# Writing a pattern's row indices earlier, and waiting for scatter-adds and output halves later, in an attention and mixture-of-experts kernel

## Chip, cores and metric

The kernel runs on one core of one Trainium2 chip, as one program in one launch. The metric is the device time of an execution in microseconds (us), the median of the runs shown. Shorter is better.

## What is computed

The input x has 4 batches of 512 tokens with 256 features. The result is x plus two branches that both read the layer-normed x: an attention with low-rank queries and keys (16 heads, causal), and a mixture of 64 experts with the best 8 for each token, in which an expert takes its first 64 tokens and no more. Cut to what matters here:

```python
attn = where(causal, (q_full @ k_full.T) * scale, -inf)
out_a = (softmax(attn) @ v).reshape(B, S, H * V_HEAD) @ w_o

slot_expert, slot_token = topk_idx.reshape(-1), repeat(arange(T), K)
dest = where(pos < CAP, slot_expert * CAP + pos, E * CAP)
buf = zeros((E * CAP + 1, h)).at[dest].set(xf[slot_token])        # gather the rows of each expert
hmid = silu(xb @ w_gate) * (xb @ w_up)
yb = hmid @ w_down
out_m = zeros((T, h)).at[slot_token].add(yb[dest] * topk_w)       # scatter-add them back
x + out_a + out_m
```

## The kernel before

The program is written engine by engine: each engine has one function with its instructions in the order in which it runs them, and engines wait for one another on semaphores (`wait_ge`). An instruction that waits holds back all that stands behind it on its engine.

**Stages.** First come norms, routing and projections (up to about 205 us of the profiled execution). Then the attention core and the experts run interleaved (to about 529 us). At last the attention result goes through the output projection and is added to x and to the experts' sums (to the end).

**The interleaved stage.** The attention is cut into 128 units: a batch, a tile of 32 queries of all 16 heads, numbered t from 0 to 15, and half of the heads. A unit g needs 32 (t + 1) keys. For each, TensorE (PE) makes the scores (`scores`, L1150), VectorE (DVE) the negated row maximum (`row_max`, L934), ScalarE (ACT) the exponentials (`exps`, L651), DVE the reciprocal of the sums (`recip`, L940), GpSimd (POOL) the scaling by it (`norm`, L459; for the four largest tiles DVE takes one of the two halves, L945), PE the transposes (`probs_t`, L1180), DVE and ACT their copies out of PSUM (`pt_out`, L951 and L659), PE the product with the values for two units (`values`, L1191), ACT and DVE the result as a high and a low half (`o_high`, L664, and `o_low`, L957). Scores of unit g are written over those of unit g - 2, so `scores(g)` waits for `exps` of g - 2.

Beside them run the 64 experts in 32 pairs. Pattern p, of 32, holds units 4p to 4p + 3 and expert pair p. The order of the tiles gives batch 0 (patterns 0 to 7) the tiles 12 to 15, 0 to 3, 8 to 11 and 4 to 7, two to a pattern, and each later batch (8 patterns each) a large tile with a small one: 15 and 0, 14 and 1, and so on to 8 and 7.

**An expert pair.** Its steps are f = 0 to 3 of `experts`: PE transposes the gathered rows (L1204), multiplies by gate and up weights (L1211), DVE works out silu(gate) * up in four instructions (L970, L972, L974, L976) from the exponential that ACT gives (L674), PE transposes that (L1216) and multiplies by the down weights (L1221), and DVE scales the result by the slots' weights into Y (L980). Y has two buffers, as have the gathered rows XB.

**Gather and scatter-add.** POOL issues both, as indirect DMAs. `fetch` (L449) gathers the rows of pair p + 1; it stands between `norm(g + 2)` and `norm(g + 3)` in POOL's order. `add_rows` (L466) adds Y of pair p - 1 to the sums in memory, behind `norm(g + 3)`; it waits for the scatter-add before it to have landed. The row numbers that both use are written by one small DVE instruction, `indices` (L904), into one of four slots; it signals `s_no`. The gathered rows' landing also releases, on SyncE's queue (SP), the loads of the slots' weights (`slot_weights`, L344), and behind them stand the loads of expert weights for pair p + 4 (`load_weights`, L349).

**Around the change.** DVE's `experts(g)` with f = 0 is called in the middle of a pattern, between `o_low(2p - 1)` and `row_max(g + 4)`. There DVE waits for the scatter-adds of pairs up to p - 2 (`s_add`), which frees a Y buffer, and then writes the indices of pair p + 1. At the end, PE waits for all 64 low halves (`s_olo`, L1281) before the output projection (`project_out`, L1270), which makes 16 tiles of 128 tokens in 24 matmuls each, in four PSUM banks: tile j waits for DVE to have read tile j - 4. DVE adds each to the sums (`finish`, L1029), which POOL has made from x and two arrays of expert sums (`base`, L510 and L512) that SP loads (L396, L398), once the last scatter-add has landed (L391), and SP stores it (L402).

Of the kernel before, what the change touches and what calls it, by code (L numbers as in the profile page):

```python
# [43 lines left out]
NT = S // QT  # L44
# [4 lines left out]
UNITS = B * NT * 2  # L49
# [10 lines left out]
PAIRS = E // 2  # L60
# [25 lines left out]
def mla_moe_kernel(nc, h, w_q_a, g_q_a, w_q_b, w_kv_a, g_kv_a, w_kv_b, w_o, router_w, w_gate, w_up,  # L86
# [7 lines left out]
    with ExitStack() as ctx:  # L94
# [3 lines left out]
        def sem(name):  # L98
            return ctx.enter_context(nc.semaphore(name))
# [114 lines left out]
        for _ in range(4):  # L214
# [40 lines left out]
        s_pv, s_ohi, s_olo = sem("s_pv"), sem("s_ohi"), sem("s_olo")  # L255
# [4 lines left out]
        s_f, s_xbt, s_eg, s_hd, s_hm, s_hmt, s_y, s_add = (  # L260
            sem(n) for n in ("s_f", "s_xbt", "s_eg", "s_hd", "s_hm", "s_hmt", "s_y", "s_add"))
# [6 lines left out]
        def unit(g):  # L268
            b, v, c = g // (2 * NT), g // 2 % NT, g % 2
            return b, TORDER[b][v], c  # L270

        def keys(t):
            return QT * (t + 1)
# [11 lines left out]
        def after(eng, semaphore, value):  # L285

            if not isinstance(value, int) or value > 0:
                eng.wait_ge(semaphore, value)

        def one(i):  # L290
            return bass.ds(i, 1)
# [125 lines left out]
        def _(pool):  # L417
# [35 lines left out]
            def norm(g):  # L453

                _, t, _ = unit(g)
                pool.wait_ge(s_rin, g + 1)
                for s in range(1 if t in DVE_NORM else 2):
                    x = PR[g % 4][:, s, 0:keys(t)]
                    pool.tensor_scalar(x, x, rinv[:, g % 4, s:s + 1], 1.0, ALU.mult, ALU.mult).then_inc(s_nrm[s], 1)  # L459
# [60 lines left out]
        def _(act):  # L520
# [134 lines left out]
            def pt_out(g):  # L655
                _, t, c = unit(g)
                n = blocks(t) * P
                act.wait_ge(s_pt[1], g + 1)
                act.activation(PT[:, c, 1, 0:n], bank[:, 5, 0:n], ACT.Copy).then_inc(s_pte[1], 1)  # L659
# [57 lines left out]
        def _(dve):  # L717
# [182 lines left out]
            def indices(q, p):  # L900


                after(dve, s_add, (p - 3) * 16)
                dve.tensor_tensor(idx[:, 2 * q:2 * q + 2], ROWNO[:, one(p)].broadcast_to([P, 2]),  # L904
                                  cst[:, C_OFF:C_OFF + 2], ALU.add).then_inc(s_no, 1)
# [24 lines left out]
            def row_max(g):  # L930
                _, t, _ = unit(g)
                dve.wait_ge(s_sc, g + 1)
                x = 2 * (g % 2)
                dve.tensor_reduce(nmax[:, g % 4, :], bank[:, x:x + 2, 0:keys(t)], AX.X, ALU.max, negate=True)\  # L934
                    .then_inc(s_max, 1)

            def recip(g):
                _, t, _ = unit(g)
                dve.wait_ge(s_exp, g + 1)
                dve.reciprocal(rinv[:, g % 4, :], sums[:, g % 4, :]).then_inc(s_rin, 1)  # L940
                if t in DVE_NORM:

                    x = PR[g % 4][:, 1, 0:keys(t)]
                    dve.wait_ge(s_rin, g + 1)
                    dve.tensor_scalar(x, x, rinv[:, g % 4, 1:2], None, ALU.mult).then_inc(s_nrmv, 1)  # L945

            def pt_out(g):
                _, t, c = unit(g)
                n = blocks(t) * P
                dve.wait_ge(s_pt[0], g + 1)  # L950
                dve.tensor_copy(PT[:, c, 0, 0:n], bank[:, 4, 0:n]).then_inc(s_pte[0], 1)  # L951

            def o_low(v):
                b, t, _ = unit(2 * v)
                dve.wait_ge(s_ohi, v + 1)
                o = [OUTS[:, b // 2, t // 4, b % 2, l, :, t % 4 * QT:(t % 4 + 1) * QT] for l in range(2)]
                dve.tensor_tensor(o[1], heads(bank[:, 6, 0:2 * P], HP), o[0], ALU.subtract).then_inc(s_olo, 1)  # L957

            def experts(g):
                p, f = g // 4, g % 4  # L960
                q = p % 4
                if f == 0:

                    after(dve, s_add, p * 16 - 16)
                    if 0 < p < PAIRS - 1:
                        indices((q + 1) % 4, p + 1)
                if f == 1:

                    dve.wait_ge(s_eg, p + 1)
                    dve.tensor_scalar(D1, EG, 1.0, None, ALU.add).then_inc(s_hd, 1)  # L970
                    dve.wait_ge(s_hd, p * 3 + 1)
                    dve.reciprocal(RG, D1).then_inc(s_hd, 1)  # L972
                    dve.wait_ge(s_hd, p * 3 + 2)
                    dve.tensor_tensor(GR, bank[:, 7, 0:F], RG, ALU.mult).then_inc(s_hd, 1)  # L974
                    dve.wait_ge(s_hd, p * 3 + 3)
                    dve.tensor_tensor(HM, bank[:, 7, F:2 * F], GR, ALU.mult).then_inc(s_hm, 1)  # L976
                if f == 3:
                    dve.wait_ge(s_f, g + 1)
                    dve.wait_ge(s_wc[q % 2], p // 2 * 32 + 32)
                    dve.tensor_scalar(Y[q % 2], bank[:, 7, 0:H], WCOL[q % 2], None, ALU.mult).then_inc(s_y, 1)  # L980

# [14 lines left out]

            for p in range(PAIRS):
                g, more = 4 * p, p + 1 < PAIRS
                recip(g + 2)
                row_max(g + 3)  # L1000
                pt_out(g + 1)
                if p > 0:
                    o_low(2 * p - 1)
                experts(g)
                if more:
                    row_max(g + 4)
                recip(g + 3)
                experts(g + 1)
                pt_out(g + 2)
                o_low(2 * p)  # L1010
                if more:
                    row_max(g + 5)
                pt_out(g + 3)
                if more:
                    recip(g + 4)
                    row_max(g + 6)
                experts(g + 3)
                if more:
                    recip(g + 5)
                    pt_out(g + 4)  # L1020
# [18 lines left out]
        def _(pe):  # L1039
# [208 lines left out]
            for p in range(PAIRS):  # L1248
                g, more = 4 * p, p + 1 < PAIRS
# [20 lines left out]
            def project_out(b, n):  # L1270

                after(pe, s_o, b * 4 + n - 3)
                for hp in range(HP):
                    o = [OUTS[:, b // 2, n, b % 2, l, hp, :] for l in range(2)]
                    for k, (x, w) in enumerate(((0, 0), (0, 1), (1, 0))):
                        ins = pe.matmul(bank[:, n, 0:H], o[x], WVO[:, w, hp, :], start=(hp == 0 and k == 0),
                                        stop=(hp == HP - 1 and k == 2))
                ins.then_inc(s_fin, 1)

            pe.wait_ge(s_exp, UNITS)  # L1280
            pe.wait_ge(s_olo, UNITS // 2)  # L1281
            for b in range(B):
                for n in range(4):
                    project_out(b, n)

# [28 lines left out]
```

## Time and profile before

| | |
|---|---|
| median of 3 runs | 581.58 us (581.37 to 582.69) |
| the profiled execution | 581.47 us |
| its span | 579.6 us |
| PE busy | 531.7 us, 92% of the span, 4010 matmuls |
| DVE busy | 418.7 us, 72%, 1114 instructions |
| ACT busy | 350.2 us, 60%, 1059 instructions |
| POOL busy | 324.9 us, 56%, 461 instructions |
| mean granted TensorE clock | 0.953 of full speed |

The profile shows one execution on the core. The span runs from its first to its last instruction; the execution's own time is 1.87 us longer. Busy time of an engine leaves out register, branch and semaphore instructions. Where an engine sat idle, the trace names what ended the idle time, the releaser. Matmuls overlap each other in the engine, so each one's duration is longer than the distance to the next, and the spans on POOL are rough.

### The profile page before, as it was taken

How to read it: one execution, taken by the hardware profiler on the slowest of the kernel's cores; microseconds unless marked ns; L12 is line 12 of the kernel's file. 1: busy time of each engine (PE TensorE's matmuls, PEld its weight loads, DVE VectorE, ACT ScalarE, POOL GpSimd, SP SyncE). 2: the span in 40 equal slices, each digit the busy share in tenths (PEclk: the TensorE clock that was granted, in tenths of full speed). 3: DMA queues.
4: the chain of work that ended last, by engine and by line, in shares of the span. 5: the costliest groups of instructions: out<-in, count | busy, mean ns of one | idle time of the engine just before them, and what ended most of it. 6: DMA issues, size and time to landing. Idle time of an engine off the chain costs nothing.

```text
span 579.6 us, 12483 instructions
## 1 busy us (share of the span) xinstructions
PE 531.7 (92%) x4010; PEld 360.6 (62%) x4010; DVE 418.7 (72%) x1114; ACT 350.2 (60%) x1059; POOL 324.9 (56%) x461
## 2 busy tenths in 40 slices
PE   2979998998989889899999999999999999998994
PEld 1645553555555456677666777666676666776883
DVE  5657754988899778777878887888788887873111
ACT  2765643656566666777766777667776777772000
POOL 0023014888788834676755676655766566663653
PEclk9995557999999999999999999999999999999998
DMA  8995634000000130543434434343434434322764
GB/s 276 222 377 182 119 77 118 2 2 0 1 0 1 3 104 12 121 101 79 111 76 82 103 79 107 74 102 73 90 96 84 102 75 102 84 31 39 231 210 123
DMA packets 76009, 56.11 MB, mean 97 GB/s; under 512 B 28592, under 2 KB 74544, under 8 KB 75696
## 3 DMA queue, kind: packets, MB, share of 16 engines
q1 hardware_dynamic: 68816, 45.51, 28.4%
q0 software_dynamic: 6144, 9.44, 9.8%
q8 instruction: 32, 0.52, 0.4%
q10 hardware_dynamic: 992, 0.43, 0.3%
q14 instruction: 25, 0.20, 0.1%
HBM read 38.86 MB, written 13.34 MB: 90 GB/s over the span
## 4 chain that ended last, share of the span: by engine, by line
PE 45%; DVE 8%; POOL 8%; issue 6%; DMA 2%; ACT 1%; POOLq 0%; SPq 0%; DVEq 0%; ACTq 0%
PE psum L1180 13%; PE psum L1191 10%; PE psum L1159 5%; PE psum L1161 5%; PE psum L1160 5%; PE psum L1211 4%; DVE small L934 3%; POOL work L459 3%; POOL work L510 2%; POOL work L512 2%; PE psum L1221 2%; PE psum L1163 1%; PE psum L1204 1%; DVE queries L868 1%; DVE work L951 1%
## 5 line engine op out<-in xcount | busy, mean ns | idle before, releaser
L459 POOL TENSOR_SCALAR work<-work,small 128x32 f32<-128x32 f32 (+15 forms) x224 | 111.8, 519 | 65.2 <-DVE small L940 63.3
L651 ACT ACTIVATE work<-psum,small 128x512 f32<-128x512 f32 (+3 forms) x256 | 131.8, 525 | 11.7 <-DVE small L934 10.6
L934 DVE TENSOR_REDUCE small<-psum 128x2 f32<-128x832 f32 (+15 forms) x128 | 92.3, 721 | 35.7 <-PE psum L1163 34.6
L1180 PE MATMUL psum<-constants,work 128*128 128x128 f32 x640 | 96.7, 281 | 5.9 <-POOL work L459 4.1
L1180 PEld LDWEIGHTS psum<-constants,work 128*128 128x128 f32 x640 | 69.0, 141 | 35.4 <-issue 17.9
L1127 PE MATMUL psum<-work 128*128 128x512 f16 x320 | 81.6, 389 | 3.5 <-issue 3.5
L1191 PE MATMUL psum<-work,values 128*64 128x256 f32 x640 | 80.8, 381 | 2.5 <-DVE work L951 1.9
L659 ACT ACTIVATE work<-psum 128x512 f32<-128x512 f32 (+3 forms) x128 | 56.0, 437 | 37.8 <-PE psum L1180 37.5
L951 DVE COPY work<-psum 128x512 f32<-128x512 f32 (+3 forms) x128 | 61.9, 484 | 16.9 <-PE psum L1180 15.7
L1159 PE MATMUL psum<-keys_t,queries 128*128 128x448 f16 (+15 forms) x256 | 69.9, 279 | 1.4 <-DVE queries L868 1.4
L1161 PE MATMUL psum<-keys_t,queries 128*128 128x448 f16 (+15 forms) x256 | 69.9, 279 | 0.0
L1160 PE MATMUL psum<-keys_t,queries 128*128 128x448 f16 (+15 forms) x256 | 69.9, 279 | 0.0
L624 ACT ACTIVATE work<-psum 128x512 f32<-128x512 f32 x64 | 38.4, 600 | 41.7 <-DVE work L860 40.2
L1191 PEld LDWEIGHTS psum<-work,values 128*64 128x64 f32 x640 | 44.9, 137 | 26.8 <-DVE work L951 9.7
L476 POOL TENSOR_TENSOR work<-work,constants 128x256 f32<-128x256 f32 x64 | 46.6, 729 | 25.4 <-ACT work L624 25.2
L466 POOL DMA_INDIRECT moe_sums<-work,indices x32 | 51.7, 1614 | 8.6 <-issue 5.6
L868 DVE TENSOR_TENSOR queries<-psum,queries 128x512 f16<-128x512 f32 (+1 forms) x64 | 43.7, 683 | 12.2 <-ACT queries L629 12.1
L651 ACT ACTIVATION_READ_ACCUMULATOR work<-psum,small 128x1 f32 x256 | 52.1, 203 | 0.0
L1127 PEld LDWEIGHTS psum<-work 128*128 128x128 f16 (+1 forms) x320 | 31.8, 100 | 30.3 <-issue 7.7
L1163 PE MATMUL psum<-causal_mask,identity_bf 128*128 128x32 bf16 (+3 forms) x256 | 49.3, 199 | 0.0
L478 POOL TENSOR_TENSOR work<-work 128x256 f32<-128x256 f32 x64 | 46.5, 726 | 5.0
L1134 PE MATMUL psum<-constants,work 128*128 128x128 f32 x256 | 39.3, 276 | 8.8 <-POOL work L478 8.6
(140 smaller groups left out, 937.2 us busy)
## 6 DMA issues: line engine op xcount, KB each, us to landing
work<-in_L_ffn_w_gate_dram SPq DMA_DIRECT2D x32, 192.0 KB, 2.7
work<-in_L_ffn_w_up_dram SPq DMA_DIRECT2D x32, 192.0 KB, 2.9
work<-in_L_ffn_w_down_dram SPq DMA_DIRECT2D x32, 192.0 KB, 3.4
moe_sums<-queries SPq DMA_DIRECT2D x1, 4224.0 KB, 16.8
work<-moe_sums SPq DMA_DIRECT2D x32, 128.0 KB, 2.4
queries<-in_L_attn_h_dram SPq DMA_DIRECT2D x4, 512.0 KB, 8.9
queries<-in_L_attn_w_o_dram SPq DMA_DIRECT2D x1, 2048.0 KB, 26.2
token_rows<-work SPq DMA_DIRECT2D x1, 2048.0 KB, 21.6
```

Of the source, the lines that this page charges most:

```text
L459: pool.tensor_scalar(x, x, rinv[:, g % 4, s:s + 1], 1.0, ALU.mult, ALU.mult).then_inc(s_nrm[s], 1)
L651: ins = act.activation(PR[g % 4][:, s, 0:n], bank[:, 2 * (g % 2) + s, 0:n], ACT.Exp, bias=nmax[:, g % 4, s:s + 1], accum_out=sums[:, g % 4 ...
L659: act.activation(PT[:, c, 1, 0:n], bank[:, 5, 0:n], ACT.Copy).then_inc(s_pte[1], 1)
L934: dve.tensor_reduce(nmax[:, g % 4, :], bank[:, x:x + 2, 0:keys(t)], AX.X, ALU.max, negate=True)\
L951: dve.tensor_copy(PT[:, c, 0, 0:n], bank[:, 4, 0:n]).then_inc(s_pte[0], 1)
L1127: ins = pe.matmul(bank[:, n, :], x, w[c], start=(k == 0), stop=(k == 4))
L1159: pe.matmul(o[:, 0:nk], q[0], k[0], start=True, stop=False)
L1160: pe.matmul(o[:, 0:nk], q[0], k[1], start=False, stop=False)
L1161: pe.matmul(o[:, 0:nk], q[1], k[0], start=False, stop=True)
L1163: ins = pe.matmul(o[:, nk - QT:n], identb[:, :], maskb[:, 0:n - nk + QT], start=False, stop=True, skip_group_check=True)
L1180: ins = pe.transpose(bank[:, 4 + s, k * P:(k + 1) * P], PR[g % 4][:, s, k * P:(k + 1) * P], ident)
L1191: ins = pe.matmul(bank[64 * s:64 * s + 64, 6, 0:2 * P], V[:, b * QB + k, :], PT[:, :, s, k * P:(k + 1) * P], start=(k == 0), stop=(k == bl ...
```

## The change

Three edits. The write of the next pair's row indices moves from the middle of a pattern to its start on DVE. DVE's wait for scatter-adds moves from there to the scaling of the experts' result (f = 3). PE waits for the low halves by batch: for 16, 32, 48 and 64 of them before the four tiles of each batch, where it waited for 64 before the first.

```diff
@@ DVE, experts(g) @@
-                if f == 0:
-
-                    after(dve, s_add, p * 16 - 16)
-                    if 0 < p < PAIRS - 1:
-                        indices((q + 1) % 4, p + 1)
...
                 if f == 3:
                     dve.wait_ge(s_f, g + 1)
+                    after(dve, s_add, p * 16 - 16)
                     dve.wait_ge(s_wc[q % 2], p // 2 * 32 + 32)
@@ DVE, the loop over patterns @@
                 g, more = 4 * p, p + 1 < PAIRS
+                if 0 < p < PAIRS - 1:
+                    indices((p + 1) % 4, p + 1)
                 recip(g + 2)
                 row_max(g + 3)
                 pt_out(g + 1)
                 if p > 0:
                     o_low(2 * p - 1)
-                experts(g)
                 if more:
                     row_max(g + 4)
@@ PE, the output projection @@
             pe.wait_ge(s_exp, UNITS)
-            pe.wait_ge(s_olo, UNITS // 2)
             for b in range(B):
+                pe.wait_ge(s_olo, NT * (b + 1))
                 for n in range(4):
                     project_out(b, n)
```

`indices` keeps its own wait, for the scatter-adds of the pairs up to p - 3, the last of which used the slot before.

DVE's order from the end of pattern 7 to the middle of pattern 8, before the change (names in brackets are the semaphores waited for):

```order
L934 TENSOR_REDUCE small<-psum 128x2 [waits s_sc]
L980 TENSOR_SCALAR work<-psum,slot_weights 128x256 [waits s_wc1,s_f]
L940 RECIPROCAL small<-small 128x2 [waits s_exp]
L945 TENSOR_SCALAR work<-work,small 128x512 [waits s_rin]
L951 COPY work<-psum 128x512 [waits s_pt0]
L940 RECIPROCAL small<-small 128x2 [waits s_exp]
L934 TENSOR_REDUCE small<-psum 128x2 [waits s_sc]
L951 COPY work<-psum 128x512 [waits s_pt0]
L957 TENSOR_TENSOR queries<-psum,queries 128x8x32 [waits s_ohi]
L904 TENSOR_TENSOR indices<-slot_rows,constants 128x2 [waits s_add]
L934 TENSOR_REDUCE small<-psum 128x2 [waits s_sc]
```

and with the change (lines 970 to 980 are 965 to 976 now):

```order
L934 TENSOR_REDUCE small<-psum 128x2 [waits s_sc]
L976 TENSOR_SCALAR work<-psum,slot_weights 128x256 [waits s_wc1,s_add,s_f]
L940 RECIPROCAL small<-small 128x2 [waits s_exp]
L945 TENSOR_SCALAR work<-work,small 128x512 [waits s_rin]
L951 COPY work<-psum 128x512 [waits s_pt0]
L904 TENSOR_TENSOR indices<-slot_rows,constants 128x2 [waits s_add]
L940 RECIPROCAL small<-small 128x2 [waits s_exp]
L934 TENSOR_REDUCE small<-psum 128x2 [waits s_sc]
L951 COPY work<-psum 128x512 [waits s_pt0]
L957 TENSOR_TENSOR queries<-psum,queries 128x8x32 [waits s_ohi]
L934 TENSOR_REDUCE small<-psum 128x2 [waits s_sc]
```

The index write has moved ahead of a reciprocal, a row maximum, a copy and a low half; the scaling of the experts' result has a third semaphore to wait for. No other instruction of DVE has moved.

PE's order where the interleaved stage meets the output projection, before:

```order
L1221 MATMUL psum<-work 64x256
L1191 MATMUL psum<-work,values 64x256 [waits s_olo,s_pte1,s_pte0]
L1191 MATMUL psum<-work,values 64x256 x3
L1276 MATMUL psum<-w_values_out,queries 128x256 [waits s_olo,s_exp]
L1276 MATMUL psum<-w_values_out,queries 128x256 x95
L1276 MATMUL psum<-w_values_out,queries 128x256 [waits s_o]
```

and with the change:

```order
L1218 MATMUL psum<-work 64x256
L1188 MATMUL psum<-work,values 64x256 [waits s_olo,s_pte1,s_pte0]
L1188 MATMUL psum<-work,values 64x256 x3
L1273 MATMUL psum<-w_values_out,queries 128x256 [waits s_olo,s_exp]
L1273 MATMUL psum<-w_values_out,queries 128x256 x95
L1273 MATMUL psum<-w_values_out,queries 128x256 [waits s_o,s_olo]
```

The matmuls are the same; the first now waits for 16 low halves instead of 64, and the first of each later batch waits for its own.

## Rows read from the trace of the kernel before

**Rows 1.** Busy time by engine in the interleaved stage and the last one.
```profile
205.00:529.00 324.00, 312.45 (x2768) 220.79 (x2768) 258.07 (x669) 231.75 (x797) 195.55 (x286) 1.00 0.37 84
529.00:579.60 50.60, 42.08 (x384) 37.50 (x384) 7.03 (x17) 0.00 (x0) 24.64 (x33) 0.97 0.58 170
```
**Rows 2.** PE's waits, 205 to 529 us: total us, times, longest.
```profile
PE psum L1180 <- POOL work L459: 4.1, 10, 0.5
PE psum L1216 <- DVE work L976: 1.6, 3, 0.9
```
**Rows 3.** What POOL's gathers (L449) waited for: total us, times.
```profile
  DVE indices L904: 56.7, 30
```
**Rows 4.** DVE in order of time, pattern 16: start, duration, instruction, idle before.
```profile
370.34 0.15 DVE L940 RECIPROCAL small<-small 128x2 f32<-128x2 f32 x1
370.67 0.22 DVE L934 TENSOR_REDUCE small<-psum 128x2 f32<-128x64 f32 x1 [0.17 <-PE psum L1163]
371.24 0.69 DVE L951 COPY work<-psum 128x512 f32<-128x512 f32 x1 [0.34 <-PE psum L1180]
372.18 0.15 DVE L904 TENSOR_TENSOR indices<-slot_rows,constants 128x2 uint32<-128x2 f32 x1
372.95 1.16 DVE L934 TENSOR_REDUCE small<-psum 128x2 f32<-128x960 f32 x1 [0.62 <-PE psum L1163]
374.02 0.15 DVE L940 RECIPROCAL small<-small 128x2 f32<-128x2 f32 x1
```
**Rows 5.** POOL in order of time, pattern 16.
```profile
370.59 0.55 POOL L459 TENSOR_SCALAR work<-work,small 128x32 f32<-128x32 f32 x2 [0.32 <-DVE small L940]
373.13 1.12 POOL L449 DMA_INDIRECT work<-token_rows,indices  x1 [1.98 <-DVE indices L904]
374.29 0.56 POOL L459 TENSOR_SCALAR work<-work,small 128x32 f32<-128x32 f32 x2
375.11 1.62 POOL L466 DMA_INDIRECT moe_sums<-work,indices  x1 [0.25 <-issue]
```
**Rows 6.** POOL in order of time, pattern 2.
```profile
236.85 1.16 POOL L449 DMA_INDIRECT work<-token_rows,indices  x1 [1.30 <-DVE indices L904]
238.83 1.62 POOL L466 DMA_INDIRECT moe_sums<-work,indices  x1 [0.17 <-issue]
239.99 1.48 POOL L459 TENSOR_SCALAR work<-work,small 128x96 f32<-128x96 f32 x3
```
**Rows 7.** DVE and PE in pattern 2.
```profile
236.40 0.17 DVE L940 RECIPROCAL small<-small 128x2 f32<-128x2 f32 x1
236.80 0.21 DVE L970 TENSOR_SCALAR work<-work 128x96 f32<-128x96 f32 x1 [0.23 <-ACT work L674]
239.29 0.15 DVE L940 RECIPROCAL small<-small 128x2 f32<-128x2 f32 x1
...
238.43 0.31 PE L1216 MATMUL psum<-constants,work 128*96 128x128 f32 x1 [0.85 <-DVE work L976]
240.90 0.33 PE L1180 MATMUL psum<-constants,work 128*128 128x128 f32 x1 [0.36 <-POOL work L459]
```
**Rows 8.** DVE's first silu instruction: ns least, median, most; its waits for ACT.
```profile
L970 DVE TENSOR_SCALAR work<-work x32: 189/278/958, 214.2 to 524.1; 128x96 f32<-128x96 f32 x32
...
DVE work L970 <- ACT work L674: 2.1, 9, 0.3
```
**Rows 9.** The end: PE's projection; DVE's sums, what they waited for; SP's loads.
```profile
529.38 42.08 PE L1276 MATMUL psum<-w_values_out,queries 128*128 128x256 f16 x384 [1.02 <-DVE queries L957]
...
L1029 DVE TENSOR_TENSOR work<-psum,work x16: 423/424/425, 538.8 to 574.1; 128x256 f32<-128x256 f32 x16
  POOL work L512: 38.5, 16
...
L396 SPq DMA_DIRECT2D work<-in_L_attn_h_dram x16: 345/346/1377, 533.9 to 568.8; - x16
```
**Rows 10.** The last scatter-add on POOL.
```profile
530.00 1.57 POOL L466 DMA_INDIRECT moe_sums<-work,indices  x1 [3.05 <-DMA moe_sums<-work,indices]
```

## Prediction

> **What bounds the kernel.** I read the busy time by stretch first, then PE's waits, then one pattern of each kind in order of time, and the end. In the interleaved stage PE is busy for 312.45 of 324.00 us, all of it at full granted clock [rows 1]. So whatever the other engines gain there, the stage can shorten by what PE stands idle, 11.6 us at most, and by nothing unless PE waited for the thing that comes earlier. Of PE's waits two kinds touch the change: ten for POOL's scaling (L459), 4.1 us, and three for the end of silu (L976), 1.6 us [rows 2]. In the last stage, 50.6 us, PE is busy for 42.08 us, yet each of DVE's 16 sums waited for POOL's L512 and none for PE [rows 9].
>
> **The index write, and the gather behind it.** All 30 gathers waited for it, 56.7 us in total, 1.9 us each [rows 3]. In pattern 16 the write ends at 372.33 and the gather begins at 373.13, 0.80 later; POOL had been free since 371.14 [rows 4, 5]. Now the write stands ahead of the reciprocal at 370.34 [rows 4]: it ends at about 370.5, and 0.8 later, 371.3, is about where POOL comes free, if the 0.15 us of the write push the scaling ahead of it to 371.3. So the gather moves forward by some 1.8 us and the wait all but vanishes. What does that free? POOL's next scaling, norm(g + 3), began at 374.29, as the gather ended at 374.25; its reciprocal ended at 374.17 [rows 4, 5]. It gains 0.05 us, not 1.8, and so does the scatter-add at 375.11. In such a pattern the wait is hidden behind the reciprocal, and I cost it at nothing.
>
> It is different where tiles are small. In pattern 2 the gather runs from 236.85 to 238.01, norm(g + 3) behind it, the scatter-add from 238.83, and norm(g + 4) only at 239.99, 1.16 after the scatter-add's start [rows 6], though its reciprocal was there at 239.44; PE waited 0.36 us for it at 240.90 [rows 7]. With the gather out of the way, norm(g + 3) can begin 0.1 after its reciprocal's end (236.57), the scatter-add goes out some 1.3 us earlier, and norm(g + 4) begins at about 239.55: 0.44 earlier, which covers the wait. **Gain 0.36 us**, once. PE's other nine waits for L459 share 3.7 us [rows 2]. An occasion of this kind needs POOL to be late by itself, and in pattern 16, which stands for the later batches, POOL had been free for 2 us before the gather and its scatter-add ends at 376.7, well before the next pattern. Bounds for the sum: 0 and 4.1 us; I take 0.36.
>
> **What the write costs DVE in its new place.** 0.15 us, 30 times, 4.5 us, taken from one place and put in another. Where it was, a wait for PE of 0.62 us followed, so removing it there gives nothing. Where it goes, the row maximum waits 0.17 us for PE and the copy after it another 0.34 us [rows 4], so 0.15 is covered twice. The reciprocal and the scaling behind it do come 0.15 later, but PE transposes that scaling's result only behind the score, gate-and-up and value products. Cost nothing; if both idle times were gone it would be up to 4.5 us.
>
> **The wait for scatter-adds.** At f = 3 it asks for pairs up to p - 2. The scatter-add of such a pair was issued a whole pattern before, as the one at 375.11 is in pattern 16 for a result scaled near the end of pattern 17. The old place was earlier and did not stall either: no idle time stands before L904 [rows 4]. The queue behind it (reciprocal, copy) therefore isn't held. A third semaphore on that instruction costs at most some tens of ns beside work; nothing in the sum.
>
> **DMA queues.** The gather lands 1.8 us earlier, and with it SP's slot weights and the three expert weight loads behind them in SP's order. They then overlap the scatter-add issued at 375.11 [rows 5], not follow it. The next scatter-add and the moved wait come a pattern later (324 / 32 = 10 us [rows 1]), so even a doubled landing hides. Nothing.
>
> **A new neighbour on POOL.** norm(g + 3) moves forward, in patterns where POOL was late, to where DVE begins silu. L970, the first instruction of silu, takes 189 ns at least, 278 in the median and 958 at most [rows 8], though its work is always the same: something beside it stretches it, and the gather beside it was issued just then. In pattern 2 it waited for ACT's exponential and began at 236.80 [rows 7], after the time (236.67) at which norm(g + 3) can now start. That scaling is two instructions of 64 keys: one of 32 keys takes 0.28 us (0.56 for two) [rows 5], one of 96 keys 0.49 (1.48 for three) [rows 6]; I take 0.3 each. If L970 is held for the first of them, it begins at 236.97, 0.17 late; for both, at 237.27, 0.47 late. The silu chain is what PE waits for there (0.85 us before L1216) [rows 7], so all of that would lengthen the pattern. Lower bound: nothing, or a gain where L970 now runs free of the gather. DVE waited for ACT before L970 nine times [rows 8]; only in small patterns does PE then wait for silu, three times [rows 2]. I take 0.2 us, the hold of one small scaling.
>
> The Trainium skill, SBUF — State Buffer, section "Who interferes with whom", says that a VectorE tensor_scalar in a two-port mode and any GpSimd instruction exclude each other for a whole instruction, whoever issued first. It speaks against this change: by it L970 would always pay the rest of a scaling that began before it. The trace fits it so far: L970, begun 0.05 us before the gather, kept its 0.21 us [rows 6, 7], and its longest took 958 ns [rows 8]; that a scaling holds it no row here shows.
>
> **The output projection.** PE was idle for 1.02 us before it, for the last low half [rows 9]; now it starts at once, at about 528.4. But it ended at 571.46, and the last sum began at 574.1 [rows 9], having waited for POOL, which waits for SP's loads. Those start at 533.9, when the last scatter-add, issued at 530.00 after waiting 3.05 us for the one before [rows 9, 10], has landed. From the first to the last of DVE's 16 sums it is 35.3 us, 2.35 us each. PE makes a tile in 42.08 / 16 = 2.63 us and begins 9.4 us before the first sum, so it delivers the last 2.6 us before it is used. Starting 1.0 us earlier makes that up to 3.6 us; a part is lost where a tile waits for its bank. Gain 0; if the end were PE's it would be 1.02.
>
> **The sum.** - 0.36 + 0.2 = - 0.16 us against the profiled execution's 581.47, which stands 0.11 below the median of 581.58. Forecast: **581.3 us**, no change. About 0.2%, 1.16 us, is what a measurement of this kernel can tell from none.
>
> **Rivals.**
> 1. *The end follows PE* (or PE's earlier tiles speed the end in another way). Then 1.02 + 0.36 = 1.4 us are gained: 580.1. Against it, 38.5 us of waits for POOL in 16 of 16 sums and none for PE. Chance 0.07.
> 2. *POOL's waits were behind more of PE's stalls than I see.* The 4.1 us for L459 go, 577.4 with all, 579.5 with half. For it, 56.7 us of POOL's time are freed; against it, the reciprocal in pattern 16 arrives just before the gather ends. Chance 0.07.
> 3. *The scaling holds silu back*, slower than before: one mechanism, POOL's norm(g + 3) starting ahead of L970. It decides wherever DVE waits for ACT before L970 and PE's L1216 follows silu directly. Three waits of PE are of that kind; 0.47 us in each of the three is 1.4, less 0.36: 582.5. If all nine paid 0.47 it would be 4.2 - 0.36: 585.3. Against it, in the other 23 patterns L970 follows its reciprocal at once, while POOL starts only 0.1 us behind one (370.49 to 370.59 [rows 4, 5]). Chance 0.12, two thirds of it below 582.7. The rule of the Trainium skill on SBUF — State Buffer, above, would bring this case.
> 4. *The index write delays the row maximum*: up to 4.5 us, 586.0, if the idle times of 0.17 and 0.34 are missing in most patterns. Chance 0.03.
> 5. *The gather doesn't move*, since it waits for something else (the read of its buffer): everything stays, 581.5. It is within the forecast. Chance 0.03.
>
> **How the numbers follow.** The forecast with its own range, 581.0 to 581.8 (a hold of 0 to 0.5 us, runs that scatter by some tenths), has 0.68. Rivals 1 and 2 add the low side, of which I take in down to 580.0; rival 3 the high side to 582.6. Left out are most of rival 2, the tail of 3, and 4. Faster by over 0.2% (below 580.4): 0.07 + 0.06 = 0.13. Slower (above 582.7): 0.04 + 0.03 + a little for what I haven't seen, 0.08. Within: 0.79.
>
> **What would show it.** Right: POOL's waits of L449 for L904 fall from 56.7 us to a few; the gather of pattern 16 starts some 1.8 us earlier against its neighbours; PE busy in the stage is the same and its waits for L459 fall by 0.4 at most; the wait of 1.02 us before the projection is gone, and DVE's sums still all wait for L512. Wrong: a new wait of PE before L1216 or in more patterns; the span of the last stage shorter by 1 us; L980 idle for a scatter-add; L970's median above 278 ns.

## The result, and the profile after

The change makes the kernel about 3 us faster. The median is 578.82 us (577.59 to 582.63, 22 runs) beside 581.75 for the kernel before (579.98 to 584.02, 22 runs): a ratio of 0.9948, 95% interval 0.9937 to 0.9959. That is clear of the 0.2% that a measurement tells from no change, and below the range of 580.0 to 582.6. The forecast of no change was wrong. The profiled execution took 577.59 us where the one before took 581.47, 3.9 less; its last scatter-add was issued 2.86 us earlier, at 527.14, and the rest lies behind it.

Two lines of the page after, then busy time by engine in the stretches of [rows 1]; the last one now ends 3.9 us earlier.

```profile
span 575.7 us, 12457 instructions
...
PE 530.1 (92%) x4010; PEld 360.2 (63%) x4010; DVE 415.0 (72%) x1114; ACT 350.6 (61%) x1059; POOL 325.6 (57%) x461
```
```profile
205.00:529.00 324.00, 314.11 (x2800) 223.72 (x2801) 254.83 (x669) 232.07 (x797) 197.81 (x287) 1.00 0.38 84
529.00:575.70 46.70, 38.78 (x354) 34.29 (x352) 6.79 (x16) 0.00 (x0) 23.03 (x32) 0.97 0.63 184
```

The same 324 us now hold 2800 matmuls, 32 more than in [rows 1], because the projection has begun inside them. PE's clock is 1.00 in both, so the gain is not a matter of the clock.

PE's waits in the interleaved stage (total us, times, longest), and what POOL's gathers (L449) waited for:

```profile
PE psum L1177 <- POOL work L459: 3.7, 9, 0.5
PE psum L1213 <- DVE work L971: 1.5, 3, 0.9
```
```profile
  issue: 5.2, 31
```

The listed waits of PE fell by 0.4 and 0.1 us [rows 2]. The gathers' 56.7 us behind the index write [rows 3] are gone, and no gather waits for DVE any more. So far this is what was forecast, and these two views do not show 3 us. The line that does is DVE's first instruction of silu (L970, now L965), ns least, median, most, and first and last start:

```profile
L965 DVE TENSOR_SCALAR work<-work x32: 188/210/401, 214.2 to 521.3; 128x96 f32<-128x96 f32 x32
```

It was 189/278/958 [rows 8]. It also serves as the measure of the stage: both kernels run it first at 214.2 us, and last at 524.1 before and 521.3 after. From first to last start it is 309.88 us before and **307.14 after, 2.7 less**. "Stage" means this distance below. The prediction's signs of being right came, but that 15 of DVE's 16 sums wait for L512 and not all: in pattern 16 the gather starts 0.77 us behind the start of the scaling ahead of it, where it was 2.54, so 1.8 earlier. Of its signs of being wrong one came, the shorter end, and that by chance, as is shown below; a fall of L970's median, to 210 ns, was not on its list.

**Where the 2.7 us came from.** Pattern 14 before, POOL, DVE and PE in order of time (start, duration, instruction, idle before):

```profile
352.53 1.13 POOL L449 DMA_INDIRECT work<-token_rows,indices  x1 [1.88 <-DVE indices L904]
...
352.87 0.96 DVE L970 TENSOR_SCALAR work<-work 128x96 f32<-128x96 f32 x1 [0.26 <-ACT work L674]
...
355.12 0.41 DVE L951 COPY work<-psum 128x256 f32<-128x256 f32 x1
...
355.25 0.31 PE L1216 MATMUL psum<-constants,work 128*96 128x128 f32 x1
...
355.68 0.30 PE L1180 MATMUL psum<-constants,work 128*128 128x128 f32 x1
```

and the same pattern after:

```profile
350.08 1.13 POOL L449 DMA_INDIRECT work<-token_rows,indices  x1 [0.15 <-issue]
...
352.08 0.36 DVE L965 TENSOR_SCALAR work<-work 128x96 f32<-128x96 f32 x1 [0.27 <-ACT work L674]
...
353.73 0.41 DVE L951 COPY work<-psum 128x256 f32<-128x256 f32 x1
...
354.32 0.27 PE L1213 MATMUL psum<-constants,work 128*96 128x128 f32 x1
...
354.43 0.27 PE L1177 MATMUL psum<-constants,work 128*128 128x128 f32 x1
```

Before, the gather runs from 352.53 to 353.66. L970 begins 0.34 into it and ends at 353.83, 0.17 behind it, after 0.96 us for work that takes 0.19 to 0.21 elsewhere. After, the gather ended at 351.21 and L965 takes 0.36. From L970's start to the copy L951 it is 2.25 us before and 1.65 after. PE feels it, though no idle time stands at its matmuls: from the start of L1216 to the start of the transpose behind it is 0.43 us before, 0.11 after. The durations of matmuls are modelled and overlap, and the longer ones before (0.31 where it is 0.27 after) fill the gap: 355.25 + 0.31 leaves 0.12 us to 355.68, too little to stand out. The way from silu to that transpose is short: the transposes are written into the PSUM bank which the copy L951 empties, and L951 stands behind silu in DVE's order. It ends at 355.53 before, 0.15 us ahead of the transpose.

I compared the same matmuls of the two traces pattern by pattern. Pattern 2 gains some 0.5 us, pattern 3 0.1, pattern 6 loses 0.15. Each of the three later batches gains 0.25 in its sixth pattern (13, 21, 29), ahead of the transpose, and 0.48 in its seventh (14, 22, 30): 0.17 ahead of L1216 and 0.31 between it and the transpose. That is 0.73 for a batch, 2.2 in all. The sum, 2.65, is the stage's 2.7 but for less than 0.1 us.

**The end.** PE's first projection tiles, DVE's sums (L1026, was L1029) with what they waited for, and SP's loads:

```profile
537.66 0.60 PE L1273 MATMUL psum<-w_values_out,queries 128*128 128x256 f16 x4 [1.48 <-DVE work L1026]
...
L1026 DVE TENSOR_TENSOR work<-psum,work x16: 423/425/425, 537.1 to 570.2; 128x256 f32<-128x256 f32 x16
...
  POOL work L512: 35.8, 15
...
L396 SPq DMA_DIRECT2D work<-in_L_attn_h_dram x16: 345/348/892, 530.9 to 565.1; - x16
```

The 1.02 us wait before the projection is gone and another takes its place: tile 4 waits 1.48 us for its PSUM bank, until DVE has added tile 0. DVE's sums still follow POOL, 15 of 16 times. The last sum began 44.1 us behind the last scatter-add before [rows 9, 10], 43.1 after; that 1 us is not the change's, as the second experiment and the others after it show.

### The profile page after: what moved, and what is told of

The parts are those of the page before. It is cut to its first block, busy times and chain, and to the rows that moved or that the text cites. A ratio compares the mean times of both kernels' runs of the same rounds, so it can differ in the third digit from the quotient of the medians.

```text
span 575.7 us, 12457 instructions
## 1 busy us (share of the span) xinstructions
PE 530.1 (92%) x4010; PEld 360.2 (63%) x4010; DVE 415.0 (72%) x1114; ACT 350.6 (61%) x1059; POOL 325.6 (57%) x461
## 4 chain that ended last, share of the span: by engine, by line
PE 46%; DVE 7%; POOL 7%; issue 5%; DMA 2%; ACT 1%; POOLq 0%; SPq 0%; DVEq 0%; ACTq 0%
PE psum L1177 13%; PE psum L1188 10%; PE psum L1156 5%; PE psum L1158 5%; PE psum L1157 5%; PE psum L1208 4%; DVE small L934 3%; POOL work L459 2%; POOL work L510 2%; PE psum L1218 2%; POOL work L512 1%; PE psum L1160 1%; PE psum L1201 1%; DVE queries L868 1%; DMA first_by_slot<-first_tokens 1%
## 5 line engine op out<-in xcount | busy, mean ns | idle before, releaser
L459 POOL TENSOR_SCALAR work<-work,small 128x32 f32<-128x32 f32 (+15 forms) x224 | 111.2, 505 | 113.3 <-DVE small L940 112.9
L951 DVE COPY work<-psum 128x512 f32<-128x512 f32 (+3 forms) x128 | 62.0, 484 | 17.3 <-PE psum L1177 15.1
```

## The experiments

Two theories stood at first. **A**: POOL's gather beside silu's first instruction held it, and the index write's move took the gather away from it. **B**: the gain comes from something else, such as PE starting the projection earlier or POOL being early enough for PE's waits. A row below rests on 22 runs (the change), 12 (the five kernels under it), or 5 to 10 (the rest).

| kernel | us | before, us | ratio, 95% | stage, us |
|---|---|---|---|---|
| the change | 578.82 | 581.75 | 0.9948 [0.9937, 0.9959] | 307.1 |
| PE's wait alone | 582.05 | 581.48 | 1.0015 [1.0003, 1.0027] | 309.9 |
| change without PE's wait | 578.93 | 581.48 | 0.9958 [0.9944, 0.9972] | 307.2 |
| silu's input in PSUM | 579.40 | 581.48 | 0.9971 [0.9955, 0.9988] | 307.5 |
| early write in six patterns | 579.44 | 581.48 | 0.9973 [0.9958, 0.9988] | 307.6 |
| early write in the others | 581.50 | 581.84 | 0.9994 [0.9978, 1.0009] | 309.5 |
| change, input in PSUM | 578.65 | 581.84 | 0.9945 [0.9925, 0.9965] | 307.1 |
| gather behind the scaling | 579.88 | 581.84 | 0.9961 [0.9947, 0.9975] | 308.0 |
| change, two more writes | 578.22 | 581.84 | 0.9943 [0.9922, 0.9964] | 307.2 |
| change, POOL scales all | 576.82 | 582.13 | 0.9905 [0.9889, 0.9920] | 305.5 |
| the last, input in PSUM | 576.39 | 582.21 | 0.9905 [0.9886, 0.9924] | 305.4 |
| before, POOL scales all | 579.49 | 582.21 | 0.9954 [0.9938, 0.9970] | 308.4 |

The stage of a kernel is from its one profiled execution; the kernel before was timed beside each group. Several expectations name the time at which the last scatter-add is issued. It came up to 1.8 us later than they say, since silu first ran anywhere from 213.6 to 216.1 us in these executions, and in the kernel before at 214.2. The stage leaves that out, and by it they are compared.

### The third edit alone

```diff
-            pe.wait_ge(s_olo, UNITS // 2)
             for b in range(B):
+                pe.wait_ge(s_olo, NT * (b + 1))
```

> The kernel before with the third edit alone: PE waits for the low halves by batch. Theory (the gather beside L970 was what the change removed): PE starts the projection 1.0 us earlier, the last scatter-add is issued at 530.0 as before, DVE's sums wait for POOL, and the time is that of the kernel before within 0.2% (ratio 0.998 to 1.002). Rival (the end follows PE): about 1.0 us faster, ratio 0.998 or lower, up to a third of the whole gain.

L970 of this kernel, what DVE's sums waited for, and PE's wait at the end:

```profile
L970 DVE TENSOR_SCALAR work<-work x32: 188/278/966, 216.1 to 526.0; 128x96 f32<-128x96 f32 x32
...
  POOL work L512: 37.5, 16
...
PE psum L1276 <- DVE work L1029: 1.9, 1, 1.9
```

The stage is that of before, 309.9, and the total is no shorter; the ratio leans 0.15% the other way, below what counts as a difference here. PE began the projection without a wait, then waited 1.9 us for a bank. The edit is worth nothing.

### The change without the third edit

The wait for all 64 low halves is back before the loop; the other two edits stay.

> The change without its third edit: index write early, wait for scatter-adds at f = 3, PE waits for all 64 low halves. Theory: nearly the whole gain, the last scatter-add issued at about 527.1 as in the change, 2.6 to 3.0 us faster than before, ratio 0.995. Rival (the end follows PE): 1 us of the gain is missing, ratio 0.9965 to 0.997.

```profile
L965 DVE TENSOR_SCALAR work<-work x32: 190/210/397, 215.5 to 522.7; 128x96 f32<-128x96 f32 x32
```

The stage (307.2) and the ratio are the change's. From the last scatter-add's issue (528.60) to the end of the span it is 48.6 us, as in the change (575.7 - 527.14) and without its third edit; in the kernel before it was 49.6, and with the third edit alone 48.7. In two kernels below it is 50.0 us (early write in six patterns, without the third edit) and 49.9 (the change with its input in PSUM, with it). So the 1 us at the end goes with neither kernel nor edit: it varies by execution. The gain lies in the stage, in the first two edits.

### Silu's input in PSUM, in the kernel before

ACT's exponential, which L970 reads, goes to unused columns of a PSUM bank. Gather and index write stay where they were.

```diff
-        EG, D1, RG, GR, HM = (lot(F) for _ in range(5))
+        _, D1, RG, GR, HM = (lot(F) for _ in range(5))
...
+        EG = bank[:, 7, 2 * P:2 * P + F]
```

> The kernel before, with nothing of the change, but ScalarE writes the exponential of the gate (EG) to free columns of PSUM bank 7, so that L970 reads PSUM and no longer both reads and writes the SBUF side that POOL uses. Theory (L970 was held by the gather on POOL, and late L970 made PE late): L970 takes 0.2 to 0.3 us in all 32 patterns, though the gather still runs beside it; the last scatter-add is issued 2.2 us earlier or more (527.8), ratio 0.996. Rival (the early gather itself, or POOL's freed time, gave the gain): no gain, 530.0, ratio 1.000.

The line of L971 (L970 before), then pattern 14 of this kernel:

```profile
L971 DVE TENSOR_SCALAR work<-psum x32: 235/258/258, 216.0 to 523.5; 128x96 f32<-128x96 f32 x32
```
```profile
353.98 1.13 POOL L450 DMA_INDIRECT work<-token_rows,indices  x1 [1.90 <-DVE indices L905]
...
354.30 0.26 DVE L971 TENSOR_SCALAR work<-psum 128x96 f32<-128x96 f32 x1 [0.25 <-ACT psum L675]
```

This is the experiment that shows the cause. The gather waits for the index write as ever (56.8 us in all) and begins 0.32 us ahead of L971, as before; but the instruction takes 0.26 instead of 0.96, and 0.258 at most in all 32. Only the place of the exponential has changed, which ACT writes and L971 reads, and the stage is 2.3 us shorter, 85% of the change's 2.7, though every undisturbed L971 takes 0.05 us more. Held against the kernel before matmul by matmul, it gains in the same six patterns as the change and as much to 0.03 us (0.22 to 0.27 in the sixth, 0.17 and 0.31 in the seventh of a batch). What it lacks is pattern 2, where the early gather itself gives the change 0.5 us. The Trainium skill, SBUF — State Buffer, section "Who interferes with whom", says that a VectorE instruction with at most one input from SBUF, outside the two-port modes, doesn't contend with GpSimd. L971 has no input from SBUF; its mode no row here shows. The trace agrees with the rule, with 0.258 us at most beside 0.958.

### The early write in six patterns, and in all others

Theory A names the patterns: in each later batch the sixth and seventh (13, 14, 21, 22, 29, 30), where L970 took 0.80 and 0.96 us. Of these two kernels one writes the indices early in those alone, the other everywhere else. In both the wait for scatter-adds stays in the middle of the pattern.

```diff
+            def early_write(p):
+                return p >= 8 and p % 8 in (5, 6)
...
-                    if 0 < p < PAIRS - 1:
+                    if 0 < p < PAIRS - 1 and not early_write(p):
                         indices((q + 1) % 4, p + 1)
...
                 g, more = 4 * p, p + 1 < PAIRS
+                if 0 < p < PAIRS - 1 and early_write(p):
+                    indices((p + 1) % 4, p + 1)
```

> The kernel before, with the index write at the start of the pattern only in the fifth and sixth pattern (counted from 0) of each later batch, six of 30, all else as before. Theory: these six hold the long L970 (0.80 and 0.96 us) and give 0.74 us a batch, 2.2 us; the last scatter-add is issued at about 527.8, ratio 0.996. Rival (the gain is spread over all patterns): six thirtieths of it, 0.5 us, ratio 0.999.

> The complement of the run that writes early in six patterns: the index write early in the 24 others, late in the fifth and sixth of each later batch. Theory: only what the patterns of batch 0 give, 0.4 to 0.6 us by PE's steps in the two traces; the last scatter-add at about 529.4, ratio 0.999. Rival (gain spread over all patterns): four fifths of it, 2.3 us, ratio 0.996.

L973 (L970 before) and the gathers' waits, in the first kernel:

```profile
L973 DVE TENSOR_SCALAR work<-work x32: 188/228/508, 215.5 to 523.1; 128x96 f32<-128x96 f32 x32
...
  DVE indices L904: 45.7, 24
```

and in the second:

```profile
L973 DVE TENSOR_SCALAR work<-work x32: 189/210/965, 215.2 to 524.7; 128x96 f32<-128x96 f32 x32
...
  DVE indices L904: 11.1, 6
```

Six early writes take away 11 us of POOL's waits and 2.3 us of the stage, and PE's steps in the first kernel are 0.24 to 0.27 in the sixth, 0.17 and 0.31 in the seventh pattern of each later batch, and none anywhere else. The other 24 take away 45.6 us of waits and 0.4 us of the stage: 0.5 in pattern 2 and 0.1 in pattern 3, less 0.13 in pattern 6. How long POOL waits says little; which neighbour the gather has says most of it. The two gains add to 2.6, the change's 2.7 but for 0.1, so no more than that is left for moving the wait for scatter-adds. It was not run by itself.

### The change, with silu's input in PSUM

> The change, and the gate's exponential in PSUM as well. Theory: in the change L970 (line 965 there) is still held by the first of POOL's two scalings where it waits for ScalarE, up to 0.40 us; with its input in PSUM that ends, and what the change lost in pattern 6 (0.15 us) and has left in patterns 2 and 3 comes back: 0.2 to 0.5 us below the change, last scatter-add at about 526.8, ratio 0.994 to the kernel before. Rival (L970 is no longer late where it matters): equal to the change.

```profile
L966 DVE TENSOR_SCALAR work<-psum x32: 235/257/258, 214.0 to 521.1; 128x96 f32<-128x96 f32 x32
```

The stage is 307.1, the same as the change's. The remedy of the third kernel and the change's don't add: they cure the same thing. The 0.2 to 0.5 us that I expected below the change did not come. PE is 0.12 us earlier in pattern 6, where the change had lost 0.15, and loses as much again in steps of 0.04 to 0.07 elsewhere, about what each slower L966 costs. In the other patterns the holds of up to 0.40 us that the change still has at L965 cost nothing that shows.

### The gather behind the scaling

In the kernel before, POOL's order alone is changed.

```diff
                 norm(g + 2)
+                norm(g + 3)
                 if 0 < p < PAIRS - 1:
                     fetch((p + 1) % 4, p + 1)
-                norm(g + 3)
```

> The kernel before with one edit on POOL: the gather stands behind norm(g + 3) instead of ahead of it; indices are written late as before. Theory: L970 no longer meets the gather (only a scaling, at most 0.45 us), so the later batches give their 2.2 us; but the gather and the scatter-add, 2.8 us together, now stand directly ahead of norm(g + 4), which small patterns of batch 0 pay for with some tenths each: 1 to 2.2 us faster, ratio 0.996 to 0.998. Rival (it is the gather's earlier start that gives the gain): the gather starts later than before, so no gain or slower, ratio 1.000 or more.

```profile
L970 DVE TENSOR_SCALAR work<-work x32: 188/210/383, 215.6 to 523.6; 128x96 f32<-128x96 f32 x32
```

Without any edit on DVE the longest L970 falls from 0.958 to 0.383 us and the stage by 1.9 us. It is a second way to take the gather away from silu, and gives two thirds of the gain. The stage stays 0.8 us longer than the change's, and PE's steps say where: the six patterns give the same as in the change, to 0.01 us, but in patterns 2 and 3, where the change gains 0.6 us, this kernel loses 0.2.

### Two more writes

Is the write's 0.15 us free in its new place? Behind the early write DVE writes twice more, into unused columns.

```diff
                 if 0 < p < PAIRS - 1:
                     indices((p + 1) % 4, p + 1)
+                    for c in range(2):
+                        dve.tensor_tensor(small[:, 42 + 2 * c:44 + 2 * c], ROWNO[:, one(p + 1)].broadcast_to([P, 2]),
+                                          cst[:, C_OFF:C_OFF + 2], ALU.add)
```

> The change with two more instructions like the index write right behind it (they write unused columns), 0.15 us each, 60 in all, 9 us of DVE time. Theory: DVE has idle time of 0.14 us at least, mostly over 0.5 us, before the row maximum and the copy that follow, so the first 0.15 us are free and of the other 0.30 us a part shows: 0 to 2 us slower than the change. Rival (the write's place costs its full length): 9 us slower than the change, ratio 1.010 to the kernel before.

The sixty writes take DVE 10.3 us (0.15 in the median, one 0.48), and the stage is 307.2 where it was 307.1. The place is free.

### POOL scales both halves of the largest tiles

If POOL and DVE hold each other, another such pair stands in this kernel: for the four largest tiles POOL scales one half (L459) while DVE scales the other (L945). Here POOL does both, in the change.

```diff
-DVE_NORM = (12, 13, 14, 15)
+DVE_NORM = ()
```

> The change, with VectorE's half of the scaling of the four largest tiles (L945, fp32 from and to SBUF, 0.43 to 0.49 us) given to POOL, so that POOL scales both halves everywhere. In the kernel before, POOL's scaling of 512 keys takes 0.97 to 0.99 us where L945 runs beside it and 0.70 where it doesn't. Theory (the two engines keep each other out in both directions): POOL's scaling of 512 keys takes about 0.70 us everywhere. PE then gets the first half 0.28 us sooner and the second at 1.4 instead of 0.5 us after the reciprocal, which it needs about 1.25 us after it: within 0.5 us of the change either way, ratio 0.993 to 0.997 to the kernel before. Rival (POOL's 0.98 us is its own length): both halves take 2 us, PE waits 0.7 us more in each pattern with a large tile, 12 of 24 in the later batches: 8 us slower than the change.

POOL's scalings of 512 keys, grouped by shape (busy us, mean ns of one, idle before); first in the change, then in this kernel, with PE's waits for the scaling there:

```profile
L459 POOL TENSOR_SCALAR work<-work,small 128x512 f32<-128x512 f32 x8 | 7.9, 984 | 8.4 <-DVE small L940 8.4
```
```profile
L459 POOL TENSOR_SCALAR work<-work,small 128x512 f32<-128x512 f32 x16 | 10.8, 685 | 6.8 <-DVE small L940 6.8
...
PE psum L1177 <- POOL work L459: 1.0, 6, 0.2
```

I expected the change's time to within 0.5 us either way, and that was wrong. It is 1.6 us less in the stage, and the ratio's interval lies wholly below the change's. The ratios differ by 0.0043, 2.5 us; their intervals, 5 runs and 22, leave room for the stage's 1.6. A scaling of 512 keys takes POOL 984 ns beside DVE's and 685 without it. Both halves on POOL are 1.37 us, only 0.39 more than one half beside DVE. PE's waits for L459 fell from 3.7 to 1.0 us. Each later batch gains 0.67 us, all of it in its four patterns with a large tile, and the first two patterns, which hold large tiles only, lose 0.4. DVE pays a little in its turn: the early index write, 0.15 us in most patterns, takes 0.51 in patterns 8, 16 and 24, where it now meets a scaling on POOL. This kernel beats both.

### The same with silu's input in PSUM, and the same in the kernel before

> The change, POOL scaling both halves everywhere, and the gate's exponential in PSUM: no VectorE instruction of the stage is left that reads and writes SBUF alone in a form that POOL met. Theory: L970 is 0.26 us everywhere, but the run with the exponential in PSUM on the change alone gained nothing measurable, so this one equals the run in which POOL scales both halves: ratio 0.990 to 0.991, its stage (first to last L970) 305.2 to 305.6 us. Rival (the holds that are left still cost PE something, PE's three waits for silu): 0.5 to 1 us less.

> The kernel before, with POOL scaling both halves everywhere, and no other edit. Theory (two separate holds: POOL's scaling behind L945 in patterns with a large tile, L970 behind the gather in patterns with middle tiles): L970 still takes up to 0.96 us here, POOL's scaling of 512 keys 0.69 us; the gain over before is that of POOL scaling both halves alone, 1.6 to 2.4 us, ratio 0.996 to 0.9975, first to last L970 308.3 us. Rival (the two gains overlap or need each other): the gain here differs from that by 1 us or more.

L966 of the first and L970 of the second:

```profile
L966 DVE TENSOR_SCALAR work<-psum x32: 235/258/260, 214.3 to 519.7; 128x96 f32<-128x96 f32 x32
```
```profile
L970 DVE TENSOR_SCALAR work<-work x32: 187/266/973, 215.2 to 523.6; 128x96 f32<-128x96 f32 x32
```

With PSUM added the stage is 305.4 beside 305.5: as in the change, nothing is left at silu to cure. In the kernel before, POOL's scaling of both halves gives 1.5 us of stage (I had expected 1.6; the ratio, 0.9954, is a little below the 0.996 to 0.9975 expected, within its interval) and leaves L970 at 0.973. The change gives 2.7, the two together 4.4. The two holds are separate and their gains add, to 0.2 us.

## Why the prediction was wrong

**The gather's early start "at nothing" is the step that failed.** I asked what POOL could do earlier once the gather was out of its way, and answered it rightly but for 0.05 us: in pattern 16 norm(g + 3) begins 0.12 us behind its reciprocal's end, before and after. I never asked who else would be rid of the gather. The prediction itself named L970's 189, 278 and 958 ns [rows 8], said that something beside it stretches it and that the gather was issued just then, and gave "a gain where L970 now runs free of the gather" as the lower bound. It gave that bound no number and no rival. Whoever had taken the longest L970s and looked at their neighbours would have found 0.80 and 0.96 us in two patterns of each later batch, always inside a gather; up to 0.6 + 0.76 us in three batches is 4.1 us at most, and 2.2 us is what came. Pattern 16, which I took to stand for the later batches, is one in which L970 took 0.19 us. One pattern did not stand for eight.

**"By nothing unless PE waited for the thing that comes earlier"** was right, and I read PE's waits too narrowly. I took the list of PE's idle times, 1.6 us in three waits for silu [rows 2]. The late transposes in six patterns (13 and 14 and their like) aren't in it. The distance between the starts of two matmuls, held against the same pair in an unheld pattern or kernel, shows them: 0.43 against 0.11 us.

**Pattern 2, gain 0.36 us: right.** Norm(g + 4) was expected at about 239.55:

```profile
236.97 0.61 POOL L459 TENSOR_SCALAR work<-work,small 128x64 f32<-128x64 f32 x2
...
239.54 0.67 POOL L459 TENSOR_SCALAR work<-work,small 128x96 f32<-128x96 f32 x2 [0.18 <-DVE small L940]
```

It began at 239.54, and PE's wait for it is gone. The gather moved forward by 1.06 us, not 1.8, and the scatter-add went out 1.08 us earlier, where I had said 1.3. PE's transposes that follow came 0.58 us closer, more than the 0.36 of listed idle time, and 0.09 of it was lost elsewhere in the pattern.

**The scaling that holds silu back, +0.2 us: the mechanism is there, the size was too large.** Norm(g + 3) of pattern 2 began at 236.97, not 236.67, because the gather still ran until 236.92. L965 began at 236.76 and took 0.25 us where L970 had taken 0.21 [rows 7]: 0.04, not 0.17. (The prediction's 0.49 us for a scaling of 96 keys was a third of a line in which three overlap each other and the scatter-add; in the change they take 0.33 to 0.35. The 0.3 for 64 keys held: 0.31 to 0.32.) And that 0.04 is the gather's: L965 ended 0.09 us behind the gather's end, as the held ones do, and the scaling only began 0.21 us after it. PE's wait before the silu transpose grew from 0.85 to 0.89. Pattern 6 is where the mechanism of the prediction shows, in the change:

```profile
272.91 0.83 POOL L459 TENSOR_SCALAR work<-work,small 128x192 f32<-128x192 f32 x2 [0.33 <-DVE small L940]
...
273.04 0.36 DVE L965 TENSOR_SCALAR work<-work 128x96 f32<-128x96 f32 x1 [0.23 <-ACT work L674]
```

A scaling that began before it holds L965 until its first instruction ends: 0.36 us where it was 0.21, and the pattern loses 0.15. Rival 3 thus had the mechanism but not its weight. By the rule of the Trainium skill cited there (SBUF — State Buffer, "Who interferes with whom") the hold lasts for the whole other instruction. For scalings the change's trace agrees in eight patterns (3, 6, 13, 14 and their like): L965 ended 0.07 us behind a scaling that had begun up to 0.16 us before it. In patterns 0 and 1 it began 0.31 and 0.33 us into a scaling and kept its 0.20; there DVE's own L945 had begun ahead of that scaling. In four patterns (4, 12, 20, 28) it began 0.02 to 0.03 us behind a scaling's start and kept 0.21, which doesn't agree if starts are true to that. The same rule covers the gather, a GpSimd instruction of 1.13 us, and spoke for the change more than against it; I had applied it to one neighbour only.

**What was right.** The index write in its new place costs nothing (two more cost nothing either), rival 4 falls. The moved wait costs nothing: the scaling (L976) sat idle for PE alone, never for a scatter-add. The early projection gives nothing, rival 1 falls, and it was shown by itself. Rival 2 falls as it was put: 0.4 us of the 4.1 went. The gathers did move, so rival 5 falls. In numbers: -0.36 and +0.2 became about -0.6 (patterns 2 and 3) and +0.15 (pattern 6), and a term of -2.2 was missing. That the median came out 2.9 us lower is the stage's 2.7 and no luck; that the profiled execution was 3.9 lower is 1 us of luck at the end.

## What to carry to other kernels

When an instruction on one engine moves, list its neighbours in time on the others, in every kind of pattern, and look at their spread: a fixed amount of work that takes 189 ns at one place and 958 at another is a price that somebody pays, and it deserves a term. Waits of the bounding engine that are shorter than the overlap of its own instructions show no idle time; look for them in the distance between starts. A helper that is idle for 56.7 us is no gain in itself: 45.6 of them were worth 0.4 us here, and the other 11 were worth 2.3.

## What the runs showed that was not expected

**GpSimd's issue of an indirect DMA holds a small VectorE instruction that reads and writes SBUF, but not always.** In the kernel before, L970 ended 0.01 to 0.18 us behind the gather's end in 21 patterns, and took up to 0.96 us for it (0.19 in the three that began last). POOL and DVE in order of time in patterns 11, 12 and 13 of that kernel, each gather with its L970:

```profile
323.67 1.12 POOL L449 DMA_INDIRECT expert_rows<-token_rows,indices  x1 [1.82 <-DVE indices L904]
...
324.33 0.51 DVE L970 TENSOR_SCALAR work<-work 128x96 f32<-128x96 f32 x1
...
333.18 1.12 POOL L449 DMA_INDIRECT work<-token_rows,indices  x1 [1.63 <-DVE indices L904]
...
333.74 0.21 DVE L970 TENSOR_SCALAR work<-work 128x96 f32<-128x96 f32 x1
...
342.72 1.13 POOL L449 DMA_INDIRECT expert_rows<-token_rows,indices  x1 [1.82 <-DVE indices L904]
...
343.17 0.80 DVE L970 TENSOR_SCALAR work<-work 128x96 f32<-128x96 f32 x1 [0.20 <-ACT work L674]
```

Begun 0.66 and 0.45 us into the gather it was held, begun 0.56 into it it was not, and so in the same patterns of the two later batches. Others begun 0.10, 0.24 and 0.47 us in kept 0.20 or 0.21 as well, and one begun 0.38 in (pattern 3) took 0.41 and ended 0.34 ahead of the gather's end. It isn't one offset that decides; what does stays open, and no experiment tried it. By the rule of the Trainium skill, SBUF — State Buffer, section "Who interferes with whom", a tensor_scalar in a two-port mode that begins inside a GpSimd instruction is blocked until that ends; for the three begun 0.10, 0.24 and 0.47 us in, for the one at 0.38, and for the three at 0.56, the trace doesn't agree.

**Two engines at once can be hardly faster than one.** Two halves of 512 keys at the same time took POOL 984 ns for its own; one after the other on POOL they take 1370. The kernels that divide the work are longer in the stage by 1.5 us (the kernel before) and 1.6 us (the change) than the same without division. POOL's 984 ns are measured beside L945; that L945 is what stretches them follows from the 685 without it, in two kernels.
